# Next batch's row transposes and compression inside the attention units, dt products and first scan step ahead of the last output tiles and the gate

## The diff under test

The row transposes ("xt", two halves) go to positions 24 and 26, the compression ("in") to 27 and 29, and the row statistics from position 24 to 16. The compressed rows lie in xn instead of probs. The compressed norm is taken at 34, ahead of the convolution, its transposes ("ct") move from the next front to 37 and 47. Output tiles 0 and 1 go to 35 to 38, x_proj to 39, the dt products to 40 and 41, and the last two output tiles stand behind them. The step widths (du) move from the next front to 47, and in the front the spread of B, the decays and the first scan step stand ahead of the rotation, the keys and the gate. The y copy stands ahead of the queries' copies. The prologue follows the same order.

```diff
-HALVES = [UNITS + k for k in (5, 6, 7, 9, 11, 13, 14, 15)]
+HALVES = [UNITS + k for k in (3, 4, 5, 6, 11, 12, 14, 15)]
-NORM_AT = UNITS - 8
+NORM_AT = UNITS - 16
+XT_AT, IN_AT = (UNITS - 8, UNITS - 6), (UNITS - 5, UNITS - 3)
+PROLOGUE = (UNITS, UNITS + 1) + XT_AT + IN_AT + tuple(range(UNITS + 2, LAST + 1))
...
-            comp = probs[:, :, :, :].rearrange("p k e s -> p (k e s)")[:, 0:NT * (2 * CQ + KR)].rearrange("p (t c) -> p t c", t=NT)
+            comp = xn[:, :, 0:2 * CQ + KR]
...
-            sc_uses = [("kn", 0, (kn_evac, 1, 0)), ("v", 0, (v_evac, 1, 0))] + q_uses(0)
+            sc_uses = q_uses(0)[:1] + [("kn", 0, (kn_evac, 1, 0)), ("v", 0, (v_evac, 1, 0))] + q_uses(0)[1:]
...
+                if n in IN_AT:
+                    sc_uses.append(("in", IN_AT.index(n), (in_evac, IN_AT.index(n) + 1, 1)))
...
 # TensorE, the next batch's input side
-                    if n == UNITS + 2:
-                        stream_transposed(i, b)
-                    if n in (UNITS + 3, UNITS + 4):
-                        compress(i, b, n - UNITS - 3)
-                    if n == UNITS + 8:
+                    if n in XT_AT:
+                        stream_transposed(i, b, XT_AT.index(n))
+                    if n in IN_AT:
...
+                        compress(i, b, IN_AT.index(n))
+                    if n == UNITS + 7:
                         x_proj(i, b)
-                    if n in (UNITS + 10, UNITS + 12):
-                        dt_proj(i, b, (n - UNITS - 10) // 2)
+                    if n in (UNITS + 8, UNITS + 9):
+                        dt_proj(i, b, n - UNITS - 8)
+                    if n == UNITS + 5:
+                        pe.wait_ge(*comp_ready(b, 1))
...
 # TensorE, the front
                     if n == FIRST:
...
+                        pe.wait_ge(*bc_ready(i, 1))
+                        spread(0).then_inc(b_spread.sem, 1)
                         pe.wait_ge(*ct_evac(i, 2))
+                        project_rope(i, 0)
...
 # ScalarE
-                    if n == UNITS + 6:
+                    if n == UNITS + 4:
                         act.wait_ge(*cn_rstd(b, 2))
...
+                        decays(i, 0)
+                        decays(i, 1)
+                        load_row(i, 0)
...
+                        if not first:
+                            gate(i)
...
                     if n == FIRST + 3:
+                        take_u(i)
                         nope(i, 0)
                         nope(i, 1)
...
 # VectorE
                 def next_batch(i, n, b):
+                    if n == UNITS + 2:
+                        compressed_norm(i, b)
                     if n == UNITS + 3:
                         convolution(i, b)
                     if n == UNITS + 5:
                         silu(i, b)
-                    if n == UNITS + 6:
-                        compressed_norm(i, b)
-                    if n == UNITS + 8:
+                    if n == UNITS + 7:
                         split_bc(i, b)
...
                     if n == UNITS + 15:
                         softplus_sum(b)
+                        step_widths(b)
...
-                            step_widths(i)
-                        if n == FIRST + 1:
-                            rotate(i, 0)
...
-                        if n == FIRST + 2 and not first:
-                            gate(i)
                         if n == FIRST + 3:
+                            rotate(i, 0)
+                            if not first:
+                                gate(i)
                             second_zeros(i)
...
-                        if n in (UNITS + 9, UNITS + 12, LAST):
-                            add_attention(i, (n - UNITS - 9) // 3, last_turn)
+                        for k, at in enumerate((UNITS + 9, UNITS + 12, LAST) if last_turn else (UNITS + 6, LAST, LAST)):
+                            if n == at:
+                                add_attention(i, k, last_turn)
```

More of the change, by code:

```diff
@@ L399, in decoder_kernel, with earlier @@
                     sc_uses.append(q_uses(g + 1)[k // 2])
[L400 to L404, removed]
+                if n in IN_AT:
+                    sc_uses.append(("in", IN_AT.index(n), (in_evac, IN_AT.index(n) + 1, 1)))
+            sc_half = [k % 2 for k in range(len(sc_uses))]
+            for use, half in ((("inp", 0, (inp_evac, 1, 1)), 0), (("inp", 1, (inp_evac, 2, 1)), 1),
+                              (("wo", 0, (x1_ready, 1, 0)), 0), (("xp", 0, (rows_ready, 1, 1)), 1),
+                              (("dt", 0, (dt_evac, 1, 1)), 0), (("dt", 1, (dt_evac, 2, 1)), 1),
+                              (("wo", 1, (x1_ready, 2, 0)), 0), (("wo", 2, (x1_ready, 3, 0)), 1)):
+                sc_uses.append(use)
+                sc_half.append(half)
             sc_place = {(kind, n): at for at, (kind, n, _) in enumerate(sc_uses)}
             def sc_slot(kind, n):
-                return SC[:, 2 * (sc_place[kind, n] % 2):2 * (sc_place[kind, n] % 2) + 2, :]
+                half = sc_half[sc_place[kind, n]]
+                return SC[:, 2 * half:2 * half + 2, :]
             def wo_slot(k, last_turn):
                 return SC[:, 2 * (k % 2):2 * (k % 2) + 2, :] if last_turn else sc_slot("wo", k)
+            def earlier(i, uses, half, at):
+                k = at - 1
+                while half(k) != half(at) or k >= 0 and isinstance(i, int) and i == B - 1 and uses[k][2][2] == 1:
+                    k -= 1
+                return k
             def free(eng, i, uses, at):
@@ L419, in sc_free @@
             def sc_free(eng, i, kind, n):
-                free(eng, i, sc_uses, sc_place[kind, n] - 2)
+                free(eng, i, sc_uses, earlier(i, sc_uses, lambda k: sc_half[k], sc_place[kind, n]))
             def unit(n):
@@ L431, in blocks @@
                 return [b[k:k + 4] for k in range(0, len(b), 4)]
-            tr_uses = [("ct", c, (ct_evac, c + 1, 0)) for c in range(3)]
-            tr_uses += [("yt", t, (yt_read, t + 1, -1)) for t in range(NT)]
+            tr_uses = [("yt", t, (yt_read, t + 1, -1)) for t in range(NT)]
             pt_first = []
@@ L443, in decoder_kernel @@
                         tr_uses.append(("pt", m, (pt_evac, m + 1, 0)))
-            tr_uses += [("xt", c, (xt_evac, c + 1, 1)) for c in range(ND)]
+                if n + 2 in XT_AT:
+                    h = XT_AT.index(n + 2)
+                    tr_uses += [("xt", c, (xt_evac, c + 1, 1)) for c in (2 * h, 2 * h + 1)]
+            tr_uses += [("ct", c, (ct_evac, c + 1, 1)) for c in range(3)]
             tr_place = {(kind, n): at for at, (kind, n, _) in enumerate(tr_uses)}
@@ L451, in tr_free @@
                 at = tr_place[kind, n]
-                free(eng, i, tr_uses, at - 2 if at >= 2 else max(k for k in range(len(tr_uses)) if k % 2 == at) - len(tr_uses))
+                free(eng, i, tr_uses, earlier(i, tr_uses, lambda k: k % len(tr_uses) % 2, at))
             block = outer.enter_context(nc.Block())
@@ L642, in context_proj, with stream_transposed @@
                     last.then_inc(inp_done.sem, 1)
[L644 to L649, removed]
+                def stream_transposed(i, b, h):
+                    if h == 0:
+                        pe.wait_ge(*xn_ready(b, 1))
+                        if not in_turn(i):
+                            pe.wait_ge(w_loaded[0], NW[0])
+                    elif not in_turn(i):
+                        pe.wait_ge(*xt_evac(b, 2))
+                    for c in (2 * h, 2 * h + 1):
                         tr_free(pe, i, "xt", c)
@@ L670, in x_proj @@
                     pe.wait_ge(*u_ready(b, 1))
+                    if not in_turn(i):
+                        pe.wait_ge(*in_evac(b, 2))
                     sc_free(pe, i, "xp", 0)
@@ L727, in front @@
                             last.then_inc(ct_done.sem, 1)
-                    if n == FIRST + 1:
+                    if n == UNITS + 14:
+                        pe.wait_ge(*krot_ready(b, 1))
+                        tr_free(pe, i, "ct", 2)
+                    if n == UNITS + 15:
+                        for t in range(NT):
+                            last = tr(tr_bank("ct", 2)[0:KR, t * P:(t + 1) * P], krot[:, t, :], ident[:, :])
+                        last.then_inc(ct_done.sem, 1)
+                def front(i, n, first):
+                    if n == FIRST:
                         if first:
                             pe.wait_ge(w_loaded[2], NW[2])
+                            pe.wait_ge(*dt_evac(i, 2))
+                        pe.wait_ge(*bc_ready(i, 1))
+                        spread(0).then_inc(b_spread.sem, 1)
                         pe.wait_ge(*ct_evac(i, 2))
-                        pe.wait_ge(*krot_ready(i, 1))
-                        tr_free(pe, i, "ct", 2)
+                        project_rope(i, 0)
+                    if n == FIRST + 1:
                         sc_free(pe, i, "kn", 0)
@@ L761, in turn @@
                             spread_inverse(i, n // 2 - 2)
[L762 to L766, removed]
```

(45 more changed lines are left out.)

34 lines of the change are left out of this document (15 added, 19 removed).

## What the kernel has to compute

```python
x = x + attn(layernorm(x))            # latent attention, causal
x = x + scan(ctx, layernorm(x))       # selective scan over the context, gated by layernorm(x)
x = x + ffn(layernorm(x))             # MXFP4 weights, 512 -> 2048 -> 512

def attn(x):                          # 16 heads, 4 groups of keys and values
    cq = norm(x @ w_dq) * gamma_q                     # 128 wide
    q = cq @ w_uq                                     # 96 plain + 32 rotated a head
    ckv = norm((x @ w_dkv)[..., :128]) * gamma_kv
    k_rope = rope((x @ w_dkv)[..., 128:])             # 64 wide
    k_nope, v = split(ckv @ w_ukv)
    return softmax(causal(q @ k.T) / sqrt(128)) @ v @ w_o

def scan(ctx, z):
    u = silu(conv4(in_proj(ctx)) + conv_b)            # 512 channels
    dt_low, Bm, Cm = split(x_proj(u))                 # 16, 16, 16 rows
    dt = softplus(dt_proj(dt_low) + b)
    state = state * exp(-dt * exp(A_log)) + dt * u * Bm    # 16 states, along the sequence
    y = sum over states of state * Cm
    return (y + D * u) * silu(z)
```

## Where the time went without the edit

| | us |
|---|---|
| median of three runs | 1305.19 |
| lowest, highest | 1302.93, 1306.39 |
| the profiled execution | 1304.36 |
| its span in the trace | 1302.6 |
| PE busy | 1017.5 (78%) |
| DVE busy | 1003.5 (77%) |
| ACT busy | 710.6 (55%) |
| POOL busy | 472.6 (36%) |

### Profiler output for the unedited kernel

The page is one execution under the profiler, slowest core; times in us unless marked ns, Lnnn a source line. Parts: engine busy times, 40 slices in busy tenths (PEclk is TensorE's granted clock), DMA queues, the critical chain, the costliest instruction groups (busy, mean ns, idle before and its releaser), DMA issues. The chain is left out here.

```text
span 1302.6 us, 16067 instructions
## 1 busy us (share of the span) xinstructions
PE 1017.5 (78%) x5405; PEld 569.1 (44%) x5426; DVE 1003.5 (77%) x1006; ACT 710.6 (55%) x1435; POOL 472.6 (36%) x187
## 2 busy tenths in 40 slices
PE   5468797986888799588878968888932378999997
PEld 3235454533455453345555434555412133444443
DVE  2599899667989966799996579999896799534434
ACT  3467677447767743766775466777203134444342
POOL 0025555202555530255553016546563245101010
PEclk9679998997999999799999978999965589999999
DMA  9026676501866660087657008666700600202020
GB/s 309 4 56 139 130 148 133 124 2 42 202 142 134 133 143 3 24 194 151 147 124 168 20 24 190 137 144 144 203 0 32 238 1 1 97 1 97 0 97 32
DMA packets 44584, 133.76 MB, mean 103 GB/s; under 512 B 7440, under 2 KB 8208, under 8 KB 35296
## 3 DMA queue, kind: packets, MB, share of 16 engines
q0 software_dynamic: 9216, 67.11, 26.6%
q1 hardware_dynamic: 25952, 48.80, 11.0%
q10 hardware_dynamic: 9344, 16.91, 4.2%
HBM read 52.98 MB, written 8.52 MB: 47 GB/s over the span
## 5 line engine op out<-in xcount | busy, mean ns | idle before, releaser
L1331 POOL TENSOR_TENSOR ring<-ring,c_sb 128x2048 f32<-128x2048 f32 x44 | 199.4, 4532 | 242.7 <-DVE ring L1111 242.7
L568 PE MATMUL SC<-k_sb,queries 128*128 128x512 f32 (+3 forms) x512 | 188.6, 478 | 68.5 <-ACT probs L833 43.0
L1111 DVE TENSOR_TENSOR_SCAN ring<-dA,ring 128x2048 f32<-128x2048 f32 x44 | 198.1, 4502 | 2.6 <-ACT dA L845 2.6
L845 ACT ACTIVATE dA<-dt,A 128x511 f32<-128x511 f32 x256 | 170.2, 721 | 7.3 <-DVE dA L1192 7.3
L833 ACT ACTIVATE probs<-SC,nmax 128x128 f32<-128x128 f32 (+3 forms) x256 | 132.7, 529 | 58.3 <-DVE nmax L1079 57.8
L568 PEld LDWEIGHTS SC<-k_sb,queries 128*128 128x128 f32 x512 | 82.8, 202 | 130.1 <-ACT probs L833 73.3
L809 ACT ACTIVATE probsT<-TR 128x512 f32<-128x512 f32 (+1 forms) x192 | 95.9, 527 | 68.6 <-PE TR L583 68.2
L1535 DVE SCALAR_TENSOR_TENSOR hlo<-hid,hscale,hhi 128x512 f16<-128x512 f32 x64 | 66.9, 1052 | 85.5 <-ACT hhi L1594 85.5
L703 PE MATMUL SC<-wo_sb,heads_out 128*128 128x512 f32 x256 | 116.1, 607 | 7.2 <-DVE xs L1043 7.2
L1079 DVE TENSOR_REDUCE nmax<-SC 128x2 f32<-128x256 f32 (+3 forms) x128 | 103.7, 813 | 17.7 <-PE SC L570 17.4
L583 PE MATMUL TR<-ident,probs 128*128 128x128 f32 x640 | 99.9, 283 | 18.9 <-ACT rT_shift L809 18.7
(11 more groups left out here) (194 smaller groups left out, 1848.1 us busy)
## 6 DMA issues: line engine op xcount, KB each, us to landing
y<-ring POOLq DMA_DIRECT2D x44, 1024.0 KB, 7.8
y<-padded POOLq DMA_DIRECT2D x20, 1024.0 KB, 7.9
c_sb<-c_scratch ACTq DMA_DIRECT2D x64, 256.0 KB, 4.3
xn<-in_x SPq DMA_DIRECT2D x5, 1024.0 KB, 8.4
zn<-x_scratch SPq DMA_DIRECT2D x5, 1024.0 KB, 6.6
xs<-in_x SPq DMA_DIRECT2D x4, 1024.0 KB, 13.9
queries<-rot SPq DMA_DIRECT2D x64, 64.0 KB, 2.3
x_scratch<-xs SPq DMA_DIRECT2D x4, 1024.0 KB, 5.4
```

The costliest lines, as they stand in the source:

```text
L568: mm(o[:, e, 0:keys], q_sb[:, g % 2, 2 * a + e, qt * P:(qt + 1) * P], k_sb[:, g, 0:keys], start=True, stop=False)
L845: last = nc.scalar.activation(dA[s % 2][:, m, 1:S], dt[:, m, 1:S], ACT.Exp, scale=A[:, m, s:s + 1])
L1111: V.tensor_tensor_scan(r, dA[s % 2][:, :, :].rearrange("p m l -> p (m l)"), r, 0.0, ALU.mult, ALU.add)\
L1331: G.tensor_tensor(by_rows(ring[s % 3]), by_rows(ring[s % 3]), c_sb[:, s % 2, :].unsqueeze(1).broadcast_to([P, NI, S]), ALU.mult).then_inc( ...
```

## Expected

VectorE was taken to bound units 24 to 29, TensorE and then a chain through all engines the boundaries. The prediction wrote 1305 - 36 + 15 + 9 = 1273, gave back half the boundary's gain and forecast 1290 us, 1272 to 1308.

## On the chip

Run time went up by 0.61%.

| | before | after |
|---|---|---|
| median, us | 1304.8 (5 runs) | 1312.96 (5 runs) |
| lowest, highest | 1302.93, 1306.39 | 1311.38, 1314.34 |
| ratio after to before | | 1.0061, 95% interval 1.0048 to 1.0073 |
| profiled execution, its span | 1304.36, 1302.6 | 1314.34, 1312.5 |
| PE, DVE, ACT, POOL busy | 1017.5, 1003.5, 710.6, 472.6 | 1018.5, 1015.5, 711.2, 478.2 |

The kernel became slower by 0.6%, 8.2 us. The forecast was 1290 us, within 1272 to 1308.

What follows compares the result with a forecast made beforehand.

Steps and rivals of the forecast that it cites:

- The addition: Whole kernel: 1305 less 36 for boundaries, plus 15 for units and 9 for the opening, written as 1273 us.
- half of the boundary's gain: Three boundaries: half their gain given back because a walked chain is rarely met in full; forecast put at 1290 us.
- Three boundaries: Between batches: compression and transposes leave the boundary, three times 12 us, 36 us saved.
- The walk: Boundary chain followed to the next batch's first row maximum, expected at about 537 us instead of 549.
- Compression as a load on TensorE in the units: Attention units: 12 us of TensorE work and a lent score slot squeeze the scores; 5 us in each of three turns.
- Last turn: Units of the last turn: no cost named; the units' charge covers three turns only.
- Opening: Before the first row maximum: convolution starts at about 40 us, row maximum moves from 86.91 to about 95; 8 to 10 us lost.
- the rotation behind the first scan: Opening: the rotation stands behind the first scan; named beside the later row maximum, with no separate size.
- The warning for the slower side: Units: compression delays scores by its full 12 us per turn; with the opening's loss 1315 us; slower had chance 0.19.

## Review

### Why the prediction was wrong

The prediction said 1290 us, faster with a chance of 0.70; the kernel took 1312.96 us. **The main cause of the slowdown is that the moved work stands badly in ScalarE's and VectorE's streams and in the score halves, not that TensorE has more to do in the units: the opening lost 16.7 us and the units 22.1 us, against 27.2 us won in three boundaries.** With the order mended in six places (compressed norm and first tap in the opening, rotation, y copy, row normalisation, halves of the last turn) and the compression still whole in the units, the kernel took 1279.16 us, 0.9813 of the kernel before.

- **The addition failed first.** The prediction wrote 1305 - 36 + 15 + 9 = 1273. It is 1293, and with half of the boundary's gain (18 us) given back, as the prediction did, it is 1311 us and not 1290 us: a slower kernel, within 2 us of the measured time. The forecast of a faster one rested on a wrong sum. That 1311 lies so near is partly luck, since three terms were each off by 7 to 9 us.
- **Three boundaries, walked at 36 us, credited at 18.** Measured 27.2 us. The walk to a gain of 12 us a boundary was too long by 3 us, giving half of it back was too careful. The chain to the step widths got 14.6 us shorter in the second boundary. The front gave 4.6 us back. Its row maximum waited for the gate, the y copy (ScalarE's, of D times u) behind the gate and the queries' copies behind that, as the prediction had it; not in it was that the gate's first product grew from 2.29 to 5.01 us beside GpSimd's weighting. The rotation behind the first scan held the value product for 8.00 us, but with the rotation alone put ahead again (1315.96 us) that wait fell to 1.29 us and the three boundaries got 4.1 us longer, the gate's second product now taking 6.38 us. With the y copy also behind the queries' copies, and the repairs outside the boundary, that product took 6.38 us as well and the boundaries gained 34.3 us, near the walk.
- **Compression as a load on TensorE in the units, 5 us in each of three turns.** The three turns took 17.7 us more in their units, so the size came near, but in good part for another reason. TensorE's products set little: with three quarters of them left out the kernel took 1311.21 us, 1.8 us less, and with the order mended and all of them there the units of the three turns took 5.6 us more than in the kernel before. The larger piece was not in the sum at all. ScalarE's row normalisation, a burst of 2.92 us, moved from unit 28 to unit 20 and kept the exponentials of unit 21 back, and the scores of unit 22 share their half with that unit; TensorE waited 3.67 us, VectorE 2.99 us. Cut in four tiles over four units, the kernel took 1304.61 us, 8.4 us less; moved whole by two units, it took 1313.75 us.
- **Last turn, charged nothing.** It compresses nothing, but its units took 4.5 us more. The place in the rotation of the score halves that is kept for the compression shifts the order of the halves, so that units 27 and 28, and 29 and 30, share one, and TensorE waited 3.68 and 4.15 us for exponentials. With the halves swapped in that turn its units took 140.2 us instead of 143.2 us.
- **Opening, 8 to 10 us, because VectorE takes the norm first.** The convolution's start at about 40 us was right (41.03 us), its reason was half of it, and the loss was 16.7 us. The norm did end last, at 41.11 us, but ScalarE's first tap of the convolution, which stood behind the copies of the compressed rows (36.99 instead of 25.51 us), ended only at 39.90 us. With the norm alone behind the convolution the kernel still took 1316.6 us; with the tap ahead of the copies too, the first row maximum came 11.5 us earlier and the kernel took 1305.16 us. Of the 16.7 us, 8.9 us had come by the end of the step widths, about what the sum charged. The other 7.8 us came behind it and had no price, although the prediction names the rotation behind the first scan: the value product waited 21.25 us for it, and the rotation alone put ahead brought the first row maximum 6.0 us forward.
- **The warning for the slower side** was 1315 us by the compression holding the scores up by its full 12 us a turn. The total came close, but the mechanism is not the one that the kernel with three quarters of the compression left out shows.

An instruction whose inputs had long been ready waited for one that stood ahead of it in its own stream. The Trainium skill, page "Perfetto Trace Analysis", section "Tensor Engine Instruction (MATMUL, LD_WEIGHTS)", says that ScalarE, VectorE and GpSimd keep strictly to the order of their queues. The trace agrees for ScalarE: the first tap, which began at 25.51 us in the kernel before, began at 36.99 us, right behind the copy of 36.40 us.

The gate's slow products fall in time with GpSimd's weighting. The Trainium skill, page "SBUF — State Buffer", section "SBUF: two separate sides", says that VectorE and GpSimd share a pair of ports as an exclusive lock, which a VectorE operation with two SBUF inputs takes against a GpSimd operation that reads SBUF, and that the later one is blocked for the whole of the earlier. The trace agrees: beside GpSimd's product of 4.51 us the gate's product of 2.29 us took 5.01 us and ended when the two in a row would have; the rows stand in the last section.

What stays open is how the pieces add up. The medians of the single edits sum to about 16 us (7.8 for the opening's norm and tap, 8.4 for the normalisation, 2.7 for the halves, less 3.0 for the rotation), and all together gave 33.8 us. By stretch, in the profiled executions, they come closer. In the opening it is 11.5 us (norm and tap) and 6.0 us (rotation) alone against 15.5 us together, and in the units 12.2 us (normalisation, 1.7 us of it in the last turn, which that edit doesn't touch) and 3.0 us (halves) against 17.2 us. In the boundaries it is 4.1 us lost (rotation) against 7.1 us won together, with the y copy, the only edit not run alone. The profiled execution of the changed kernel is the highest of its five, and the mean granted clock is higher with all edits (0.922 against 0.902); what of the difference is the clock's was not separated.

### What to carry to other kernels

When work moves into a stage where another engine sets the pace, price each piece on every engine that touches it, above all its longest single burst against the slack between two steps, and look what it pushes back in a stream kept in order. Adding one use to a rotation of two buffers changes which neighbours share a buffer, also in a turn that skips the use. And add the terms twice: here the listed terms, with half of the gain given back, already gave a slower kernel. When an instruction starts late, look for every one that it waits for: with one of two holds of nearly the same length taken away, nothing moved.

### What the runs showed of the hardware

A VectorE product of two SBUF tensors, 128x2048 in 2.29 us alone, took 5.01 us when begun 1.65 us after a GpSimd product. GpSimd in the changed kernel, second boundary:

```profile
543.23 4.51 POOL L1365 TENSOR_TENSOR ring<-ring,c_sb 128x2048 f32<-128x2048 f32 x1 [5.66 <-DVE ring L1145]
```

It ended at 543.23 + 4.51 = 547.74 us; 2.29 us more is 550.03 us, and VectorE's product, recorded from 544.88 us, ended at 549.89 us. So its end fits, within 0.14 us, a product that made no progress until the other was done. The profile shows no idle time for it: the wait lies inside the record. In the kernel with the rotation put ahead GpSimd's record grew too, to 6.37 us: it began at 540.93 us, 0.26 us after VectorE's first gate product, which ended at 542.94 us, and 4.51 us more is 547.45 us against its end at 547.30 us. VectorE's second gate product, recorded from 543.07 us, ended at 549.45 us; 547.30 + 2.29 is 549.59 us. The first gate product held GpSimd's, and that held the second.

TensorE's clock made the waits dearer. In the last turn, after 3.68 us of idling, two 128x384 score products took 1.65 us at a granted clock of 0.50 (905.90 to 907.70 us), the lower of the two levels (1.2 GHz), where the kernel before needed 0.91 us at the same unit, without such a wait and at a granted clock of 1.00 (890 to 900 us), the upper one (2.4 GHz):

```profile
895.73 0.91 PE L568 MATMUL SC<-k_sb,queries 128*128 128x384 f32 x2
```

The value products of the second boundary took 3.78 us at 0.50 after a wait of 8.00 us, and 1.99 us at 1.00 after one of 1.29 us in the kernel with the rotation put ahead. In the stretch of 430 to 440 us, with its wait of 3.67 us, the granted clock was 0.83. The Trainium skill, page "TensorE: Matmul & The Clock Gate", section "What's actually happening", says that a gate passes fewer clock pulses after TensorE has been little busy; the trace agrees.

Runs of one kernel differ with the clock as well: with the rotation put ahead, the run at a mean granted clock of 0.918 took 1305.76 us, one at 0.911 took 1309.33 us and one at 0.897 took 1318.21 us.
